# A folded feed-forward matrix G computed in column tiles, with its products and the transposes around them reordered

### What does this kernel compute?

```python
x = emb of the last 16 tokens                       # (16, 1024, 16*64)
h = tanh(x @ w1 + b1) @ w2 + b2                     # (16, 1024, 1024)
h = h + attn(layernorm(h))                          # autocorrelation, top 6 lags, softmax
y = layernorm(h)
h = h + y @ W.T + bias + sum_e w_e * (y @ A_e.T) @ Bf_e.T,   w = coeffs * scales
```

### Which lines change?

G is computed in column tiles: columns 0 to 511 of its 64 rows in PSUM partitions 0 to 63, columns 512 to 1023 in partitions 64 to 127, and b2's four rows, as a product of their own (`row_product`), in four tiles of 256 columns at partitions 0, 32, 64 and 96. Its halves are copied straight into `w_hi` and `w_lo`, so two DMAs go. More of the products stand in step 0. In step 1 the transposes of h come first, and `transpose_scaled` behind both convolution halves; step 2 gets an order of its own on TensorE, with the row transposes late and `transpose_scaled` last. ScalarE, VectorE, GpSimd and the DMA queue are reordered to match, and half of the zeroing of `extra` moves from VectorE to ScalarE.

```diff
         minus_half = sb("minus_half", [P, NT])
+        zero_col = sb("zero_col", [P, 1])
         obuf = sb("obuf", [P, 4, 2, L])
...
         bias_hi, bias_lo = u_hi[1][96:100, :], u_lo[1][96:100, :]
-        g_hi, g_lo = u_hi[1][0:EB, :], u_lo[1][0:EB, :]
+        g_hi, g_lo = u_hi[1][E:EB, :], u_lo[1][E:EB, :]
...
         g_rows_in = [sem(f"g_rows_in{q}") for q in range(NT // 2)]
-        w_rows_in = sem("w_rows_in")
+        zero_set = sem("zero_set")
         acf_done = sem("acf_done")
...
                 sp.dma_start(xbar_twice[L * n:L * (n + 1)].rearrange("(c p) -> c p", p=P), xbar_rows.bitcast(F32)).then_inc(xbar_stored, 16)
-            sp.wait_ge(xbar_stored, 32)
-            sp.dma_start(lagged[:, :], bass.AP(xbar_twice.tensor, 0, [[1, P], [1, L + 5 * LAGS + 1]])).then_inc(hankel_in, 16)
-
             sp.wait_ge(extra_zeroed, 2)
...
                 to_all_strips(q, 7, bias_hi, bias_rows_in)
-            sp.wait_ge(b_rows_in, 16 * 8)
-            sp.wait_ge(g_hi_set, 1)
-            sp.dma_start(w_hi[E:P, :].bitcast(F32), g_hi[0:E, :].bitcast(F32)).then_inc(w_rows_in, 16)
+            sp.wait_ge(xbar_stored, 32)
+            sp.dma_start(lagged[:, :], bass.AP(xbar_twice.tensor, 0, [[1, P], [1, L + 5 * LAGS + 1]])).then_inc(hankel_in, 16)
+            sp.wait_ge(g_hi_set, 4)
             for q in range(NT // 2):
-                to_all_strips(q, 2, g_hi[E:EB, :], g_rows_in[q])
-                to_all_strips(q, 4, g_hi[E:EB, :], g_rows_in[q])
+                to_all_strips(q, 2, g_hi, g_rows_in[q])
+                to_all_strips(q, 4, g_hi, g_rows_in[q])
                 if q == 0:
-                    sp.wait_ge(g_lo_set, 1)
-                    sp.dma_start(w_lo[E:P, :].bitcast(F32), g_lo[0:E, :].bitcast(F32)).then_inc(w_rows_in, 16)
-                to_all_strips(q, 3, g_lo[E:EB, :], g_rows_in[q])
+                    sp.wait_ge(g_lo_set, 4)
+                to_all_strips(q, 3, g_lo, g_rows_in[q])
...
+            pool.memset(zero_col[:, :], 0.0).then_inc(zero_set, 1)
             pool.memset(minus_half[:, :], 0.0).then_inc(half_set, 1)
...
                 more = front and not last
+                early = 1 if in_step(1, g, u) else 3
                 if in_step(1, g, u):
...
                     gather(a + 1, 1 - u, a)
-                    for i in range(3):
+                    for i in range(early):
                         gather_rows(1 - u, i)
...
                 if more:
-                    for i in range(3, NT):
+                    for i in range(early, NT):
                         gather_rows(1 - u, i)
...
+            act.wait_ge(zero_set, 1)
+            nc.scalar.copy(extra[:, 2:4, :], zero_col[:, 0:1].unsqueeze(2).to_broadcast([P, 2, L])).then_inc(extra_zeroed, 1)
+
             act.wait_ge(pad_conv_done, 1)
...
-                if mid and not front:
+                if mid and (not front or in_step(1, g, u)):
                     keep_h_rows()
...
                     keep_h_rows()
-                if front:
+                if front and not in_step(2, g, u):
                     keep_et_hi()
-                if in_step(1, g, u):
-                    keep_h_rows()
                 if back:
                     tile_out(c, u, 1)
-                if front:
+                if front and not in_step(2, g, u):
                     keep_et_back()
...
                 if in_step(2, g, u):
-                    act.wait_ge(w_rows_in, 32)
+                    keep_et_hi()
+                    keep_et_back()
                     for q in range(NT // 2):
...
                     act.wait_ge(g_done, 1)
-                    nc.scalar.copy(g_hi, o_ps[0:EB, 0:2, :].rearrange("p a n -> p (a n)")).then_inc(g_hi_set, 1)
+                    act.wait_ge(b_rows_in, 16 * 8)
+                    for m in range(4):
+                        nc.scalar.copy(g_hi[:, 256 * m:256 * (m + 1)], o_ps[XW * m:XW * m + 4, 2, 0:256]).then_inc(g_hi_set, 1)
+                    for n in range(2):
+                        nc.scalar.copy(w_hi[E:P, 512 * n:512 * (n + 1)], o_ps[E * n:E * (n + 1), n, :]).then_inc(g_hi_set, 1)
                 if front:
...
-                dve.wait_ge(g_hi_set, 1)
-                nc.vector.tensor_tensor(g_lo, o_ps[0:EB, 0:2, :].rearrange("p a n -> p (a n)"), g_hi.bitcast(F32),
-                                        ALU.subtract).then_inc(g_lo_set, 1)
+                for m in range(4):
+                    cols = slice(256 * m, 256 * (m + 1))
+                    dve.wait_ge(g_hi_set, m + 1)
+                    nc.vector.tensor_tensor(g_lo[:, cols], o_ps[XW * m:XW * m + 4, 2, 0:256], g_hi[:, cols].bitcast(F32),
+                                            ALU.subtract).then_inc(g_lo_set, 1)
+                for n in range(2):
+                    cols = slice(512 * n, 512 * (n + 1))
+                    dve.wait_ge(g_hi_set, n + 5)
+                    nc.vector.tensor_tensor(w_lo[E:P, cols], o_ps[E * n:E * (n + 1), n, :], w_hi[E:P, cols].bitcast(F32),
+                                            ALU.subtract).then_inc(g_lo_set, 1)
...
                     variance(0)
-                if front and (not back or in_step(1, g, u)):
+                if front and not mid:
                     keep_et_lo()
...
                     nc.vector.tensor_scalar(var[:, :], quad[:, :], last_moments[:, 0:1], None, ALU.add).then_inc(var_ready, 1)
-                if front and back:
+                if front and mid and not in_step(2, g, u):
                     keep_et_lo()
-                if front:
+                if front and not in_step(2, g, u):
                     keep_et_top()
...
                 if in_step(2, g, u):
-                    dve.wait_ge(w_rows_in, 32)
+                    keep_et_lo()
+                    keep_et_top()
                     for q in range(NT // 2):
...
                 if in_step(1, g, u):
-                    scale_h()
                     g_lo_halves()
...
                     add_shifts(0)
-                if in_step(0, g, u):
-                    nc.vector.memset(extra[:, 2:4, :].bitcast(F32), 0.0).then_inc(extra_zeroed, 1)
+                if in_step(1, g, u):
+                    scale_h()
                 if back:
...
                 for n in halves:
-                    mm(o_ps[0:EB, n, :], w2cT[:, c, :], wT_sb[:, c, 512 * n:512 * (n + 1)], start=(c == 0), stop=False)
+                    mm(o_ps[E * n:E * (n + 1), n, :], w2cT[:, c, 0:E], wT_sb[:, c, 512 * n:512 * (n + 1)], start=(c == 0), stop=False)
+
+            def row_product(c):
+
+                for m in range(4):
+                    mm(o_ps[XW * m:XW * m + 4, 2, 0:256], w2cT[:, c, E:EB], wT_sb[:, c, 256 * m:256 * (m + 1)],
+                       start=(c == 0), stop=False)
...
                     for n in range(2):
-                        last = mm(o_ps[0:EB, n, :], xaT_sb[:, e, :], bfT_sb[:, e, 512 * n:512 * (n + 1)], start=False, stop=(e == 1))
+                        mm(o_ps[E * n:E * (n + 1), n, :], xaT_sb[:, e, 0:E], bfT_sb[:, e, 512 * n:512 * (n + 1)], start=False, stop=(e == 1))
+                for e in range(2):
+                    for m in range(4):
+                        last = mm(o_ps[XW * m:XW * m + 4, 2, 0:256], xaT_sb[:, e, E:EB], bfT_sb[:, e, 256 * m:256 * (m + 1)],
+                                  start=False, stop=(e == 1))
                 last.then_inc(g_done, 1)
...
                     weight_product(2, (0, 1))
+                    weight_product(3, (0, 1))
                     conv_half(1)
                     xa_by_columns()
-                    weight_product(3, (0, 1))
+                    weight_product(4, (0, 1))
+                    weight_product(5, (0, 1))
+                    for k in range(6):
+                        row_product(k)
                     return
                 if in_step(1, g, u):
+                    transpose_h()
                     transpose_rows()
-                    transpose_h()
-                    weight_product(4, (0, 1))
                     moments_of(0)
                     moments_of(1)
-                    for k in range(5, KC):
+                    for k in range(6, KC):
                         weight_product(k, (0, 1))
+                    for k in range(6, KC):
+                        row_product(k)
                     low_rank_products()
                     conv_half(0)
+                    conv_half(1)
                     transpose_scaled()
+                    return
+                if in_step(2, g, u):
+                    even_tile(0)
+                    four_rank_terms(0)
+                    transpose_h()
+                    moments_of(0)
+                    odd_tile(0)
+                    moments_of(1)
+                    even_tile(1)
+                    four_rank_terms(1)
+                    odd_tile(1)
+                    transpose_rows()
+                    even_tile(2)
+                    four_rank_terms(2)
+                    odd_tile(2)
+                    conv_half(0)
```

(7 more changed lines are left out.)

### What does the profiler show before the change?

The page is one execution under the profiler, slowest core; times in us unless marked ns, Lnnn a source line. Parts: engine busy times, 40 slices in busy tenths (PEclk is TensorE's granted clock), DMA queues, the critical chain, the costliest instruction groups (busy, mean ns, idle before and its releaser), DMA issues.

```text
span 388.2 us, 6719 instructions
## 1 busy us (share of the span) xinstructions
PE 373.8 (96%) x1853; PEld 271.2 (70%) x1853; DVE 277.9 (72%) x603; ACT 240.3 (62%) x361; POOL 215.3 (55%) x283
## 2 busy tenths in 40 slices
PE   1999999999999999999999999999999999999995
PEld 1664577777777777777777777777777777777763
DVE  4667367686968777786968677786869677777843
ACT  2425375766767666766667576757667676665733
POOL 5755858476573747475674747385655747130500
PEclk9999999999999999999999999999999999999998
DMA  8794445546545655555555556555465456554676
GB/s 216 234 354 101 82 143 205 203 178 215 217 158 215 229 226 224 182 209 202 210 182 216 186 226 230 216 193 214 176 225 213 162 210 233 216 216 162 273 288 258
DMA packets 28673, 80.52 MB, mean 207 GB/s; under 512 B 7064, under 2 KB 8360, under 8 KB 28656
## 3 DMA queue, kind: packets, MB, share of 16 engines
q1 hardware_dynamic: 23936, 75.81, 50.3%
q0 software_dynamic: 4096, 4.20, 6.1%
q10 hardware_dynamic: 624, 0.30, 0.4%
HBM read 12.13 MB, written 67.12 MB: 204 GB/s over the span
## 4 chain that ended last, share of the span: by engine, by line
PE 95%; DMA 2%; DVE 1%; ACT 1%; ACTq 0%; issue 0%
PE o_ps L1142 48%; PE conv_ps L1233 15%; PE conv_ps L1239 8%; PE o_ps L1170 7%; PE o_ps L1069 4%; PE sum_ps L1207 2%; PE sum_ps L1219 2%; PE mix_ps L1219 2%; PE et_ps L1197 2%; PE sum_ps L1183 2%; DMA b_col<-in_b 2%; PE o_ps L1113 1%; PE o_ps L1080 1%; PE sum_ps L1075 0%; PE et_ps L1188 0%; DVE hT L824 0%
## 5 line engine op out<-in xcount | busy, mean ns | idle before, releaser
L427 POOL DMA_INDIRECT gathered<-in_wte,idx_now x128 | 128.9, 1007 | 44.1 <-issue 34.3
L538 ACT ACTIVATE obuf<-o_ps,mean_sb,a_sb 128x512 f32<-128x512 f32 x128 | 99.8, 779 | 74.9 <-PE o_ps L1170 47.8
L743 DVE TENSOR_SCALAR obuf<-o_ps,a_sb,mean_sb 128x512 f32<-128x512 f32 x128 | 102.4, 809 | 52.5 <-PE o_ps L1142 27.6
L1142 PE MATMUL o_ps<-w_hi,u_hi 128*128 128x512 f32 x256 | 89.8, 432 | 0.0
L1142 PE MATMUL o_ps<-w_lo,u_hi 128*128 128x512 f32 x256 | 80.5, 395 | 0.0
L1142 PE MATMUL o_ps<-w_hi,u_lo 128*128 128x512 f32 x256 | 80.4, 395 | 0.0
L1233 PE MATMUL conv_ps<-et_hl,shift_hi 128*128 128x512 f32 x256 | 65.5, 398 | 0.8 <-DVE hT L824 0.8
L1233 PEld LDWEIGHTS conv_ps<-et_hl,shift_hi 128*128 128x128 f32 x256 | 48.0, 188 | 13.5 <-DVE hT L824 1.6
L1142 PEld LDWEIGHTS o_ps<-w_hi,u_lo 128*128 128x128 f32 x256 | 48.0, 187 | 11.7
L1142 PEld LDWEIGHTS o_ps<-w_lo,u_hi 128*128 128x128 f32 x256 | 48.1, 188 | 11.2
L1142 PEld LDWEIGHTS o_ps<-w_hi,u_hi 128*128 128x128 f32 x256 | 39.8, 189 | 16.7 <-issue 12.4
(11 more groups left out here) (132 smaller groups left out, 425.0 us busy)
## 6 DMA issues: line engine op xcount, KB each, us to landing
out<-obuf SPq DMA_DIRECT2D x127, 512.0 KB, 2.9
h_all<-in_wT SPq DMA_DIRECT2D x4, 1024.0 KB, 6.7
gathered<-in_wte,idx_now POOLq DMA_INDIRECT x128, 3.1
aT_sb<-in_aT SPq DMA_DIRECT2D x1, 1024.0 KB, 10.6
bfT_sb<-in_bfT SPq DMA_DIRECT2D x1, 1024.0 KB, 12.4
lagged<-xbar_twice SPq DMA_DIRECT2D x1, 672.5 KB, 3.9
obuf<-in_w SPq DMA_DIRECT2D x2, 256.0 KB, 7.4
out<-obuf SPq DMA_DIRECT2D x2, 256.0 KB
```

What stands on the lines that cost most here:

```text
L427: pool.indirect_dma_start(gathered[p][:, i, :], None, wte, bass.IndirectOffsetOnAxis(ap=idx_now[p][:, i:i + 1].bitcast(U32), axis=0),).the ...
L538: nc.scalar.activation(obuf[:, q, i % 2, 0:512], o_ps[:, 2 * (i % 2), :], ACT.Identity, bias=mean_sb[pc][:, i:i + 1], scale=a_sb[pc][:, i: ...
L743: nc.vector.tensor_scalar(obuf[:, q, i % 2, 512:L], o_ps[:, 2 * (i % 2) + 1, :], a_sb[pc][:, i:i + 1], mean_sb[pc][:, i:i + 1], ALU.mult, ...
L1142: last = mm(o_ps[:, 2 * (i % 2) + n, :], lhsT, rhs[:, 512 * n:512 * (n + 1)], start=(i % 2 == 0 and f == 0), stop=(i % 2 == 1 and f == len ...
```

### How long did it take before?

| | before |
|---|---|
| median of 3 runs | 390.15 us (390.08 to 390.44) |
| the profiled execution's own time | 390.34 us |
| its span in the profile | 388.2 us |
| PE busy | 373.8 us (96%) |
| PEld / DVE / ACT / POOL busy | 271.2 / 277.9 / 240.3 / 215.3 us |
| mean granted TensorE clock | 0.996 of full speed |
| chain that ended last | PE 95%, DMA 2%, DVE 1%, ACT 1% |
| o_ps L1069 (G's weight products), share of the chain | 4% |
| o_ps L1113 (G's low-rank products), share of the chain | 1% |

### What was predicted before the run?

TensorE was taken to bound the changed stretch. New waits of 3.3 us against 1.1 us of work saved made it about 2 us slower: 392.0 us predicted, range 388.5 to 395.5.

### What happened to the run time?

Run time went up by 2.3%.

| | before | after |
|---|---|---|
| median | 390.29 us (390.08 to 391.18, 4 runs) | 399.81 us (398.15 to 401.31, 4 runs) |
| ratio | | 1.0231 (95% interval 1.02 to 1.0261) |
| the profiled execution's own time / its span | 390.34 / 388.2 us | 401.16 / 399.1 us |
| PE busy | 373.8 us | 374.4 us |

A forecast was written before the change was run, and what follows sets the result against it.

The forecast's parts named there:

- TensorE bounds the stretch: Between 17 and 52 us: TensorE waits only 0.84 and 0.29 us, so work removed or waits added move the end one for one.
- TensorE's work on G would fall by 1.1 us: G's products: 15.4 us removed behind 17 us, against 7.7 us of pairs, 6 us of row products, 0.6 us of switches added.
- Nine pairs in column tiles: G's half products on TensorE: with both column tiles side by side a pair takes 0.86 us, together 7.7 us.
- The ten row products: Four matmuls of 256 columns each: 0.43 us if all tiles overlap, 0.86 us if two do; 0.6 us taken, 6 us in all.
- switches of tiling: On TensorE, around G's tiled products: 0.6 us added for changing between tilings.
- new waits, "together 3.3 us": TensorE's added waits: 1.2 us at each of two step borders, 1.3 for 0.84 us in step 1, tanh 0.4 us later.
- 1.2 us at the border of steps 2 and 3: After step 2's last row transposes, the next step's first tile needs both of ScalarE's copies: a 1.2 us wait.
- 1.3 us forecast: Step 1's second convolution half directly follows the first and waits for a copy and an addition: 1.3 in place of 0.84 us.
- 0.4 us more forecast: Tanh comes 0.4 us later, behind ScalarE's copies; TensorE waited 0.29 us for it before.
- the first half covers G's low halves: G's low half needs six operations in place of one of 1.21 us, which the first convolution half covers.

### Why was the prediction wrong?

**The main cause.** Step 2 got an order of its own on TensorE that the two engines which empty the output tiles did not follow. That order, with the copies of the gathered rows moved to match and nothing else changed, put into the kernel before, made its time 1.0193 times as long (1.0168 to 1.0217), of the 1.0231 of the whole change; with it taken out of the changed kernel 1.0025 was left (1.0005 to 1.0045). And with TensorE's new order kept, but tiles 4 to 7 emptied on ScalarE and VectorE ahead of the convolution's copy and addition, the ratio was 1.0073. So about 6 us (1.0231 less 1.0073) are the tiles' place in those two programs. In that last kernel a wait of 1.38 us for the scaled rows is left in front of step 3, which the order itself brings (the forecast had 1.2 us for it); the rest of its 0.7% was not taken apart.

**TensorE bounds the stretch.** Right. It was busy for 374.4 us after and 373.8 us before, with 1.4 us in it of a stretch at a lower clock. Apart from a late start, the span grew by TensorE's waits and by that stretch.

**TensorE's work on G would fall by 1.1 us.** Right in direction, somewhat small: it fell by 1.7 us. Nine pairs in column tiles had been put at 0.86 us and took about 0.93 us. The ten row products had been put at 0.6 us and took 0.45 us in a row of six and 0.49 us in rows of two, since all four tiles overlap. Those matmuls alone take 13.1 us in place of 15.4 us. The stretch from the first row transposes to step 1's first convolution half, in which TensorE waits for nothing, shrank from 27.26 to 25.58 us, so 0.6 us went to the work around them: the first eight matmul records of each of step 0's two convolution halves, which follow column tiles now, took 2.05 us in place of 1.85 us. That fits the 0.6 us that the forecast had for switches of tiling; the switches were not tried by themselves.

**The failed step: new waits, "together 3.3 us".** In the profile TensorE's waits grew by 7.5 us in steps 1 and 2 together, and 5.6 us of that are two waits in step 2. A step computes eight output tiles, 0 to 7. The forecast counted 1.2 us at the border of steps 2 and 3 for ScalarE's copies of the scaled rows, and nothing else in step 2. The wait there was 3.37 us, since in ScalarE's program the emptying of tile 6, whose space step 3's first tile needs, stood behind that half's copy, the scaled rows' two copies, one more copy and a tanh. A second wait, of 2.20 us ahead of step 2's tile 6, was not seen at all: tile 4 lay ready, and VectorE would empty it only behind an addition that waits for the convolution half in between. Both could be read from the code: on TensorE the change moved the first convolution half from behind tile 3 to behind tile 5 and the second from behind tile 5 to behind tile 7, and on the other two engines it left the emptying of tiles 4 and 6 behind those halves. The Trainium skill, "TensorE: Matmul & The Clock Gate", section "Architectural detail: the array is 16× 32×32, not 1× 128×128", says that ScalarE's and VectorE's queues are strictly first in, first out. The trace agrees, with a tile that waits in PSUM while VectorE stands idle for 2.05 us in front of that addition.

**The clock.** No term of the prediction. From 71 to 75 us, behind the wait of 2.20 us, the profile grants 0.57, near the lower of the two levels (1.2 and 2.4 GHz); a tile and its four-rank terms took 3.44 us there (from 70.94 us to the next start at 74.38), against 2.00 us at the full clock (82.78 to 84.78), so about 1.4 us went that way. With the two waits of 2.20 and 3.37 us that makes 7.0 of the 7.3 us that step 2 lost. With the tiles emptied first the wait and the slow stretch were gone together.

**Step 1's waits.** They came nearly as forecast: 1.47 us in place of 0.84 us ahead of the second half (1.3 us forecast), 1.25 us for the scaled rows at the border to step 2 (1.2 us), and the transposes of h waited 0.30 us for tanh in place of 0.29 us (0.4 us more forecast). They grew by 1.9 us, a little more than the 1.7 us that G gave back, and steps 0 and 1 took 32.99 us in place of 32.67 us. What the forecast missed is that this order buys something. With the scaling of the rows put back ahead of G's low halves and the scaled rows' transposes between the two convolution halves (and step 2 as before), those steps took 36.85 us and the kernel 395.71 us, against 392.22 us with step 1's new order. The scaling waits for beta, which came no sooner than before; behind it G's low halves took VectorE 3.19 us instead of 1.21 us and held up the addition that TensorE waits for, 3.64 us, and 2.4 us more went at a clock of 0.53 behind that wait. The forecast's step that the first half covers G's low halves holds nearly, and only with the new order: there they ended at 47.76 us, 0.7 us behind that half, and the addition began at 47.79 us, 0.1 us behind the copy that it also needs.

**The start.** The profiled execution began its first work on the token layer's factors 2.7 us later than before, ahead of anything that the change's orders reach: ScalarE's first activation waited for a small load of b1 until 11.36 us in place of 8.65 us. Two of the four timed runs after lie 2.9 us above the other two. Another 0.6 us went between there and the first row transposes; that stretch varies from 7.5 to 8.4 us over six profiled kernels, and the 8.4 us are of one that is the kernel before up to there. Of the four profiled kernels that begin like the changed one, three began late (12.0 to 12.3 us) and one as early as the kernel before (9.73 us against 9.56 us), so the start is not fixed by the program. Both profiled kernels that begin like the old one began early. What decides it, and whether the change makes a late start more frequent, was not tried. Without it the change costs about 8 us: 7.3 us in step 2 and 0.3 us ahead of it in the profile, and 398.15 and 398.45 us in the faster two runs against 390.1 to 391.2 us.

### What carries over to other kernels?

When one engine's order is changed, walk through the other engines' programs for the operations that free its buffers, and ask of each what stands in front of it; a result can lie finished for microseconds behind an operation that waits for the work just moved. Reorder the emptying with the computing, or measure each reordering by itself: here several came in one change. Step 1's new order was worth 3.9 us in the profile once G was in column tiles (36.85 against 32.99 us), and step 2's lost 7.3 us, more than four times the 1.7 us that the faster products had saved.

### What did the runs show of the hardware?

Four column tiles overlap almost fully, also with fp32 matmuls that the trace records as two records each. Six row products, 48 records of 256 columns, took 2.71 us, 0.45 us per product of eight records; in rows of two a product took 0.49 us. Eight records of 256 columns with 68 weight columns took 1.73 us one after the other in the kernel before, so the gain is 3.8 times in the longer row and 3.5 times in the shorter ones:

```profile
17.73 1.73 PE sum_ps L1075 x8
```

The Trainium skill, "TensorE: Matmul & The Clock Gate", section "Measured speedup vs the span model", has 2.38 times for three column tiles; this case's four agree with it in kind and lie nearer to the full factor. Two half products in a pair took 0.93 us where two whole ones took 1.72 us. Around the tiles 0.6 us were lost over four visits to them, which these figures leave out.

Behind which wait the clock falls was not the same in two kernels with the same two waits: behind the one of 2.20 us in the changed kernel (0.57 granted from 71 to 75 us, and 1.00 behind the wait of 3.37 us), behind the one of 3.37 us with step 2's order alone (0.51 from 78.4 to 84 us, and 1.00 from 66 to 76 us). In the kernel with step 1's old order it fell behind a wait of 3.64 us (0.53 from 50 to 56 us). Each of these is one profiled execution.
